# Empty list places of a graph attention layer: a node number past the last row, and a gather buffer filled with a ramp

**Trace summary.** The page is one execution under the profiler, slowest core; times in us unless marked ns, Lnnn a source line. Parts: engine busy times, 40 slices in busy tenths (PEclk is TensorE's granted clock), DMA queues, the critical chain, the costliest instruction groups (busy, mean ns, idle before and its releaser), DMA issues.

```text
span 193.6 us, 2361 instructions; the slowest of 8 cores (182.7 to 193.6 us)
## 1 busy us (share of the span) xinstructions
PE 119.6 (62%) x544; PEld 63.4 (33%) x546; DVE 117.6 (61%) x592; ACT 116.2 (60%) x173; POOL 70.8 (37%) x128
## 2 busy tenths in 40 slices
PE   0077546667935869305639764888984977896610
PEld 0021111145211233103204422446553755665500
DVE  0048759883856618860525498369889799874060
ACT  6417537699545598228079986499963655674210
POOL 8810006514024677740023770207814076610000
PEclk9999955558585557985675995557899699998755
DMA  5599999999989999999999999642100012101000
GB/s 149 183 322 324 352 353 339 344 323 357 140 306 327 328 334 359 177 255 127 274 337 347 345 240 257 190 207 102 42 17 0 0 35 53 22 21 27 14 21 17
DMA packets 7772, 38.55 MB, mean 199 GB/s; under 512 B 1626, under 2 KB 2778, under 8 KB 3530
## 3 DMA queue, kind: packets, MB, share of 16 engines
q1 hardware_dynamic: 6506, 35.81, 54.3%
q0 software_dynamic: 1248, 2.56, 11.4%
HBM read 37.82 MB, written 0.52 MB: 198 GB/s over the span
## 4 chain that ended last, share of the span: by engine, by line
DMA 59%; DVE 18%; issue 7%; ACT 5%; PE 4%; SPq 2%; POOL 1%; another core or an unknown queue 0%; DVEq 0%; ACTq 0%; POOLq 0%
DMA adj_ring<-adj 59%; ACT mask_ring L638 3%; DVE work L929 2%; DVE work L938 2%; DVE V L798 2%; PE bank L1245 1%; DVE bn L914 1%; DVE work L951 1%; ACT work L678 1%; PE bank L1251 1%; SPq L481 1%; DVE diag L959 1%; DVE pos L971 1%; PE bank L1232 1%; DVE mv L917 1%
## 5 line engine op out<-in xcount | busy, mean ns | idle before, releaser
L638 ACT ACTIVATE mask_ring<-adj_ring,neg_half 128x2048 bf16<-128x2048 int32 x33 | 65.6, 1997 | 46.7 <-DMA adj_ring<-adj 42.9
L1149 PE MATMUL bank<-mask_ring,pack_w 128*128 128x512 bf16 x132 | 54.1, 549 | 28.0 <-ACT mask_ring L638 28.0
L604 POOL DMA_INDIRECT work<-x,idx x39 | 40.1, 1027 | 47.1 <-DVE idx L908 34.9
L1149 PEld LDWEIGHTS bank<-mask_ring,pack_w 128*128 128x128 bf16 x132 | 12.4, 118 | 54.3 <-ACT mask_ring L638 35.3
L798 DVE MAX8 V<-bank 128x8 f32<-128x64 f32 (+2 forms) x72 | 15.6, 281 | 13.9 <-issue 8.3
L613 POOL TENSOR_TENSOR root<-var,power 128x3 f32<-128x3 f32 (+2 forms) x13 | 11.4, 881 | 32.6 <-DVE var L921 32.5
L661 ACT ACTIVATE work<-work,less_mean,root 128x128 f32<-128x128 f32 x39 | 16.2, 480 | 3.4 <-POOL less_mean L616 3.3
L1222 PE MATMUL bank<-xT,w_z 128*128 128x384 f32 (+2 forms) x26 | 15.1, 672 | 0.0
L1147 PE MATMUL bank<-cell_no,cell_w 3*128 3x512 bf16 x18 | 9.5, 530 | 9.0 <-ACT mask_ring L638 9.0
L1232 PE MATMUL bank<-diag,work 127*128 127x127 f32 (+2 forms) x78 | 12.4, 298 | 2.3 <-DVE work L951 1.5
L1232 PEld LDWEIGHTS bank<-diag,work 127*128 127x128 f32 x78 | 11.5, 213 | 5.2 <-issue 2.4
(11 more groups left out here) (152 smaller groups left out, 201.7 us busy)
## 6 DMA issues: line engine op xcount, KB each, us to landing
adj_ring<-adj SPq DMA_DIRECT2D x32, 1024.0 KB, 27.6
adj_ring<-adj_heavy SPq DMA_DIRECT2D x1, 1024.0 KB, 6.6
work<-x,idx POOLq DMA_INDIRECT x39, 7.0
x_own<-x_rows SPq DMA_DIRECT2D x1, 576.0 KB, 18.3
out<-x_own SPq DMA_DIRECT2D x7, 63.5 KB
w_sb<-w SPq DMA_DIRECT2D x1, 64.0 KB, 5.8
out<-x_own SPq DMA_DIRECT2D x1, 59.0 KB
a_sb<-a SPq DMA_DIRECT2D x2, 0.5 KB, 7.1
```

Source lines behind the costliest of these rows:

```text
L604: pool.indirect_dma_start(out=G[:, e, :], out_offset=None, in_=x[:, :], in_offset=bass.IndirectOffsetOnAxis(ap=idx[:, e:e + 1], axis=0), b ...
L638: nc.scalar.activation(mask_ring[:, q % RING, :], adj_ring[:, q % RING, :], ACT.Sign, bias=neg_half[:, 0:1]).then_inc(act_mask, 1)
L1149: last = nc.tensor.matmul(bank, pack_w[:, c * (QC // CELLS) + k, :], of_bank(mask_ring[:, q % RING, k * CELLS:(k + 1) * CELLS], bk), start ...
```

**Starting point.**

| what | value |
|---|---|
| median of 3 runs | 195.12 us |
| profiled execution: its own time, its span | 196.38 us, 193.6 us (core 4) |
| spans of the cores | 182.7 to 193.6 us |
| busy PE, DVE, ACT, POOL | 119.6, 117.6, 116.2, 70.8 us |
| share of the chain that ended last: DMA of adj into its ring | 59% |
| last such wait in the chain ends at | 124.8 us |
| DMA moved | 38.55 MB, mean 199 GB/s |
| issue to landing: adj block, gather (medians) | 27.6 us, 7.0 us |
| GpSimd's DMA_INDIRECT | 39, median 997 ns, first at 35.4 us, last at 163.4 us |

**Computes.**

```python
def reference(x, adj, W, a):            # x 8192x128 float32, adj 8192x8192 int32 (0 or 1)
    h0 = relu(layernorm(x))
    h = h0 @ W
    e = leaky_relu((h @ a[:128])[:, None] + (h @ a[128:])[None, :], 0.2)
    valid = (adj > 0) & (h.sum(axis=1) != 0)[None, :]
    att = softmax(where(valid, e, -1e9), axis=1);  att = where(valid, att, 0)
    L, top = valid.sum(axis=1), att.max(axis=1)
    attention = where(att >= 1e-4, att, 0) * L[:, None]
    attention = where((top > 1e-4)[:, None], attention, 0)
    return x + elu(h + attention @ h)
```

**Modification.** The buffer `chosen` has one more column, which holds N = 8192 all the time. Instead of 0 + node, the sum of a place is 8192 + (node - 8192) where it has an edge, and 8192 where it has none. The gather already has a bounds check at row 8191 that raises no error, so a place with 8192 is passed over and G keeps what it had there. GpSimd writes the ramp 0 to 127 into each list of G, once, behind its other constants.

```diff
-        chosen = sb("chosen", [P, MAX_CHUNK, MAX_SLOTS])
+        chosen = sb("chosen", [P, MAX_CHUNK, 1 + MAX_SLOTS])
+        less_spare = sb("less_spare", [P, 1])
...
+            pool.memset(chosen[:, :, 0], float(N)).then_inc(edges_ready, 1)
+            pool.memset(less_spare[:, :], float(-N)).then_inc(edges_ready, 1)
...
+            o.then(pool.iota(G[:, :, :], pattern=[[0, NLIST], [1, D]], base=0, channel_multiplier=0, allow_small_or_imprecise_dtypes=True))
+            o.settle()
...
-                o.then(nc.vector.tensor_tensor(chosen[:, 0:count, 0:S], less_slot[:, first:first + count, 0:S],
+                o.then(nc.vector.tensor_tensor(chosen[:, 0:count, 1:S + 1], less_slot[:, first:first + count, 0:S],
                                                L[:, :, S:S + 1].to_broadcast([P, count, S]), ALU.is_equal))
                 o.settle()
-                o.then(nc.vector.tensor_tensor(chosen[:, 0:count, 0:S], chosen[:, 0:count, 0:S], L[:, :, 0:S], ALU.mult))
+                o.then(nc.vector.scalar_tensor_tensor(chosen[:, 0:count, 1:S + 1], L[:, :, 0:S], less_spare[:, 0:1], chosen[:, 0:count, 1:S + 1],
+                                                      ALU.add, ALU.mult))
                 o.settle()
...
-                    nc.vector.tensor_reduce(idx[:, e0:e0 + count], chosen[:, 0:count, 0:S], AX, ALU.add).then_inc(picked, 1)
+                    nc.vector.tensor_reduce(idx[:, e0:e0 + count], chosen[:, 0:count, 0:S + 1], AX, ALU.add).then_inc(picked, 1)
...
-EDGE_CONSTS = 4 + NTILE
+EDGE_CONSTS = 6 + NTILE
```

**Outcome.** The kernel now needs 8.9% less time.

The kernel after the change took 178.61 us (median of 4 runs, 177.81 to 180.69), the kernel before, beside it, 195.8 us (194.55 to 196.94). The ratio is 0.911, with a 95% interval of 0.896 to 0.927: faster by 17 us, where 2.8 us were forecast. The ratio is of the fast runs alone, and the two profiled executions, 196.38 us before and 180.69 us after, are both slow ones.

What follows compares the result with a forecast made beforehand. The prediction took the DMA engines to bound the kernel up to about 125 us, with VectorE, TensorE and ScalarE work after. Its sum was 195.1 - 2.8 = 192.3 us, added work costing nothing; it predicted 192.4 us, range 189.2 to 195.0.

Steps and rivals of the forecast that it cites:

- The bound: Up to about 125 us the DMA engines bound the kernel, 98% busy from 60 to 100 us; gathers before that delay adj and the end.
- the price of an empty place: Gathers before adj is in: a list costs 0.57 us of the engines, and its 18% empty places take that share.
- The rival named: Gathers: if empty places all reading one row were slower than others, the gain would be larger, about 190 us.
- The prediction's 2.8 us: First five tiles, 27 lists gathered before adj is in: 27 x 0.57 x 0.18 = 2.8 us saved, all on the path.
- The added work: GpSimd ramp 5.3 us in idle time, two memsets about 0.2 us hidden, 13 reductions one column wider under 0.1 us.
- The feared cost: GpSimd takes longer over lists with passed-over places, say 0.5 us each, late lists in the chain: 197 us; slower 0.07.

**Why the prediction was wrong in size, and what gave the 17 us.**

The kernel became 17 us faster because 876 places without an edge no longer all read one and the same row of x. With these reads put back onto one row and all else as after the change it took 196.9 us, as before; with the same number of reads spread over 128 rows, 179.5 us.

**The bound was right for the kernel before.** The prediction said that the DMA engines bound the kernel until adj, the matrix of edges, is in, and that time taken from them by the gathers delays the end of the kernel. The rate of the stream between 60 and 100 us rose from 274 to 334 GB/s, adj was in at about 114 us and not 134 us, and of these 20 us the work behind it gave back 4.5. The prediction did not ask how far this goes: in the profile after, the chain that ended last waits for adj only until 56.3 us, where it did until 124.8 us.

**The step that failed is the price of an empty place.** The prediction put a list at 22.1 / 39 = 0.57 us of the engines and gave empty places their 18% share of it, 2.8 us in all. That took each gathered row to cost the same. It does not: the empty places of a list all read row 0, and many reads of one row cost far more than as many reads of different rows. The queue of the gathers fell from 22.1 to 8.7 us of all 16 engines on the slowest cores, so some 876 empty places had cost 13.4 us, 15 ns each, and the 4,116 others 8.7 us, 2.1 ns each. That it is the repetition was shown by changing nothing but the row that the empty places read: with row 0 for all, 196.9 us; with row 5000 for all, 194.9 us; with four rows, each for 32 partitions, 183.8 us; with a row for each partition, 179.5 us; passed over, 178.6 us. Not shown is how the memory or the engines come to this price, and which readers disturb each other, as all eight cores changed alike in every run. The price varies too: in the kernel before, core 2 had 870 empty places and core 4 had 862, counted from adj, yet the gathers of core 2 took 15.1 us of queue time and those of core 4 22.1.

**The rival named, that the empty places' reads of one row are slower than others, was the true one, and under-sized.** The prediction gave it one sentence and about 190 us. So the direction of the forecast was right, but not for the reason that its sum gives. The lead was in the profile of the kernel before: where core 4 gathered a chunk with 175 empty places of 256 its DMA rate fell to 140 GB/s with the engines busy, and core 0, with 56 empty ones in that chunk, kept 299 or more. A mean over all gathers had hidden it.

**Why 17 us from 13.4 us of queue time.** The queue time is a mean over 16 engines, and the stream ends when the last of them is done. Until 134 us the engines of the slowest core had been busy for 0.91 x 134 = 121.9 us before the change, and until 114 us for 0.96 x 114 = 109.4 us after it. That is 12.5 us less work, nearly all of the 13.4 (the rest lies with the gathers behind the stream), and 7.5 us less idle time, and the two make the 20 us. Of the idle time 5.8 us lie at the end: the DMA share before is 0.54, 0.49 and 0.34 in the three windows from 122 to 134 us, which leaves 6.5 us of all 16 engines idle; after the change it goes from 0.83 to 0.11 at once, 0.7 us idle. The loads of adj had all been issued by then, the last at 109.7 us:

```profile
L481 SPq DMA_DIRECT2D adj_ring<-adj x32: 327/328/2914, 3.3 to 109.7; - x32
```

So some engines had come to the end of their work while others still had theirs. Behind it 4.5 us were given back, since VectorE had that much more left to do; the spans of the two profiled executions differ by 15.5 us, the medians of the runs by 17.2. A likely reason for the idle engines is that the edges fill a tile's lists from the front, so that the empty places lie in the higher partitions of the last lists. The Trainium skill, page "DMA: Bandwidth & Descriptors", section "The descriptor swizzle", has each engine write a fixed set of partitions, by 8 descriptors, in a transfer to 128 partitions. An estimate by that page and the edges of core 4 gives the busiest engine 48 empty places of the first 27 lists, against a mean of 35. No view of the profile shows single engines, and no run isolated this, so the uneven load is argued; the idle engines are shown. When every place read row 0, which loads all partitions alike, the kernel was 100.4 us slower than with spread rows and the queue 101.0 us longer, nearly one for one; part of those 101.0 us lies behind the stream, so this agrees with the reason and does not prove it. In another execution of that kernel four of the cores took only 212 to 215 us.

**What passing over is worth by itself** is little: the kernel with spread rows reads all 4,992 and takes 179.5 us, the kernel that passes them over 178.6 us, with a queue 1.9 us shorter. The prediction's 2.8 us stood for this part, and the runs do not separate even it from zero in the kernel's time.

**The added work cost nothing, as forecast.** The ramp took 4.49 us (5.3 us were estimated), in GpSimd's idle time, which still had 13.5 us behind it. With the ramp and the changed computing of the node numbers, but all empty places on row 0, the kernel took 196.9 us beside 196.3 us of the kernel before. **The feared cost, that GpSimd would need longer over passed-over places, did not come:** the instruction with which it issues a gather, DMA_INDIRECT, takes 997 ns in the median before and after.

**What to carry to other kernels.**

Give the unused places of a gather different rows, or pass them over; one default row for all of them can cost more than all the useful rows, and what counts here is how many readers share a row, not how many bytes they read. When the DMA engines are busy and the rate falls, find out which transfers stand in that slice, and compare cores whose data differ, before pricing a transfer by the mean of its queue. And a queue's mean share over 16 engines can understate what it costs: here 12.5 us less work moved the end of the stream by 20 us, since the engines also stood idle for less of it.

**What the runs showed of the hardware that was not expected.**

- Reads of one 512 B row by the places of a gather, as time of all 16 engines: 22.4 ns each when all 128 places read it (2.87 us a list), 15 ns each in the mean over lists that were empty in part or wholly, 2.2 ns each over 128 rows. With the empty places on four rows, at most 32 readers to a row in a list, the queue is within 1.1 us of the spread one. These are prices of single traced executions: with every place on one row the cores of one die took 212 to 215 us in the execution without a trace, and 272 to 277 us in the traced one.
- The slow reads hold adj up too, though it comes on another queue: its own packet time hardly changes (106.4 and 104.3 us in the mean), but its rate falls to 71 GB/s over 30 us with every place on row 0. The Trainium skill, page "DMA: Bandwidth & Descriptors", section "Queues, rings and completion order", says that each engine takes its queues in turn, a packet at a time, which agrees with this.
- Neither the number of the row (0 or 5000) nor a pitch of 32 KB between the rows mattered: 196.9 and 194.9 us, 179.5 and 180.5 us.
- Passing places over by the bounds check leaves the packets of the queue: 1,248, or 32 for each list, with 2.11 MB as with 2.56 MB; 97 more of all packets are then under 512 B.
